# First loop of a graph-attention stack: value product on column strips, scores from fp16 parts, a new opening

**Profile.** How to read it: one execution, slowest core, us unless ns; L and a number is a source line. 1 busy time by engine, 2 the same in 40 slices (tenths; PEclk the granted TensorE clock), 3 DMA queues, 4 the chain that set the end, 5 groups by cost and what they waited for, 6 DMA issues and landing times.

```text
span 1611.5 us, 38683 instructions
## 1 busy us (share of the span) xinstructions
PE 1488.4 (92%) x12390; PEld 1075.7 (67%) x12390; DVE 1290.6 (80%) x4209; ACT 1126.5 (70%) x3247; POOL 462.2 (29%) x318
## 2 busy tenths in 40 slices
PE   4999999999999999899748999999999999999997
PEld 2778888888888887444336666666666666666663
DVE  5899999999989997585126888888888888888886
ACT  2877777878877887243267777777777777777761
POOL 1111121111111120010343543543443453354320
PEclk9999999999999998899979999999999999999999
DMA  3112112221221212668452222222222222222100
GB/s 112 47 66 72 65 65 69 77 75 65 65 65 65 72 54 67 217 206 225 136 163 75 77 74 79 78 72 79 84 67 85 85 72 78 79 78 72 60 21 20
DMA packets 108307, 136.27 MB, mean 85 GB/s; under 512 B 16938, under 2 KB 78410, under 8 KB 107996
## 3 DMA queue, kind: packets, MB, share of 16 engines
q1 hardware_dynamic: 86172, 109.46, 21.3%
q10 hardware_dynamic: 21440, 24.52, 5.0%
q0 software_dynamic: 640, 1.60, 0.3%
HBM read 91.84 MB, written 43.71 MB: 84 GB/s over the span
## 4 chain that ended last, share of the span: by engine, by line
PE 54%; DVE 27%; issue 9%; ACT 5%; DMA 3%; POOL 1%; DVEq 1%; ACTq 0%; POOLq 0%; SPq 0%
PE big L1099 15%; PE work L891 9%; PE big L891 7%; DVE masked L1319 5%; PE big L943 4%; DVE probsT_lo L1253 4%; DVE x L1607 3%; PE big L902 3%; PE big L885 3%; DVE z L1248 2%; DVE stats L1238 2%; PE turn L956 2%; ACT probsT_hi L676 2%; PE work L968 2%; PE turn L1115 2%
## 5 line engine op out<-in xcount | busy, mean ns | idle before, releaser
L711 ACT ACTIVATE probs<-masked,negmax 128x256 f32<-128x256 f32 x512 | 253.9, 510 | 31.1 <-DVE negmax L1319 31.1
L1581 DVE SCALAR_TENSOR_TENSOR acc<-big,coef_low,acc 128x256 f32<-128x256 f32 x448 | 216.6, 484 | 47.9 <-PE big L1099 33.4
L552 POOL TENSOR_TENSOR rstd<-var,minus_half 128x2 f32<-128x2 f32 x96 | 68.0, 708 | 623.3 <-DVE var L1244 623.2
L1319 DVE CUSTOM_DVE_ANT_0 masked<-big,mask_nm 128x256 f32<-128x256 f32 x512 | 186.3, 420 | 31.2 <-issue 11.6
L658 POOL TENSOR_TENSOR wide_masked<-wide,mask_ds 128x1024 f32<-128x1024 f32 x64 | 184.6, 2910 | 19.7 <-issue 9.6
L1253 DVE SCALAR_TENSOR_TENSOR probsT_lo<-turn,probsT_hi 128x512 f16<-128x512 f32 x256 | 164.6, 684 | 15.3 <-ACT probsT_hi L676 14.8
L676 ACT ACTIVATE probsT_hi<-turn 128x512 f16<-128x512 f32 x256 | 139.8, 601 | 21.9 <-PE turn L956 21.8
L1099 PE MATMUL big<-ew_hi,z_hi 128*128 128x512 f16 x512 | 152.9, 380 | 0.4 <-DVE acc L1581 0.3
L1099 PE MATMUL big<-ew_lo,z_hi 128*128 128x512 f16 x512 | 152.7, 380 | 0.0
L1099 PE MATMUL big<-ew_hi,z_lo 128*128 128x512 f16 x512 | 152.7, 380 | 0.0
L943 PE MATMUL big<-kT,qT 32*128 32x256 f32 x1024 | 146.3, 406 | 2.8 <-DVE v_lo L1253 2.3
(11 more groups left out here) (265 smaller groups left out, 3508.7 us busy)
## 6 DMA issues: line engine op xcount, KB each, us to landing
xl_dram<-xl ACTq DMA_DIRECT2D x27, 520.0 KB, 5.2
xl<-xl_dram SPq DMA_DIRECT2D x27, 520.0 KB, 3.6
wide<-asrc_dram SPq DMA_DIRECT2D x27, 512.0 KB, 4.0
x_in<-in_x_dram SPq DMA_DIRECT2D x32, 256.0 KB, 2.7
adj_in<-in_adj_dram SPq DMA_DIRECT2D x32, 256.0 KB, 2.9
x_keep<-in_x_dram SPq DMA_DIRECT2D x32, 256.0 KB, 2.8
x_dram<-x SPq DMA_DIRECT2D x32, 256.0 KB, 2.1
zt_dram<-z2T SPq DMA_DIRECT2D x32, 256.0 KB, 2.0
```

The source lines that it names most:

```text
L711: ins = nc.scalar.activation(probs[u % 2][:, k, :], masked[u % 2][:, k, :], ACT.Exp, bias=negmax[g][:, u, k:k + 1], scale=-1.0, accum_out= ...
L1319: ins = nc.vector.tensor_tensor_reduce(masked[u % 2][:, k, :], big4(0 if u == 0 else 1)[:, k, :], mask_nm[g][:, k % 2, :], -1.0, -2 * MASK ...
L1581: ins = nc.vector.scalar_tensor_tensor(out=acc[cg][:, t, :], in0=bank[t][:, b * D:b * D + D], scalar=coef_low[cg][:, t, 2 * two + b:2 * tw ...
```

**Old kernel.**

| | before |
|---|---|
| measured time, median of three | 1616.2 us |
| the profiled execution's own time | 1613.21 us |
| its span in the profile | 1611.5 us |
| TensorE (PE) busy | 1488.4 us, 92% |
| VectorE (DVE) busy | 1290.6 us, 80% |
| ScalarE (ACT) busy | 1126.5 us, 70% |
| GpSimd (POOL) busy | 462.2 us, 29% |

**Reference program.**

```python
x = x + _L0_gnn_ref(_layernorm(x), adj, Wq, Wk, Wv, Wo)
x = x + _L0_ffn_ref(_layernorm(x), gate_w, experts)
x = x + _L1_gnn_ref(adj, _layernorm(x), ...)
x = x + _L1_ffn_ref(_layernorm(x), ...)

def _L0_gnn_ref(x, adj, Wq, Wk, Wv, Wo):
    q, k, v = heads(x @ Wq), heads(x @ Wk), heads(x @ Wv)
    scores = einsum('bhnd,bhmd->bhnm', q, k) / sqrt(32)
    scores = where(adj.astype(bool)[:, None], scores, -inf)
    attn = softmax(scores, axis=-1)
    out = einsum('bhnm,bhmd->bhnd', attn, v)
    return relu(out.transpose(0, 2, 1, 3).reshape(b, n, d)) @ Wo
```

**Patch.** The scores are made of three fp16 products of high and low parts of queries and keys. Probabilities are kept in fp32, six of eight halves of a graph by ScalarE and two by VectorE. The value product has the values as its stationary operand (128 x 32) and the turned probabilities as the moving one, and its result comes out turned round, one head on each strip of 32 output partitions. The sums' reciprocals are therefore spread to 512 columns, turned by TensorE and multiplied in; the turning of the output is dropped. Several steps change places in the frame. In the opening, loads are reordered, the semaphores' first counts are shared out among the engines, and only the weights of queries and keys are split first.

```diff
-                    for t in range(NT):
-                        for b in range(2):
-                            c, at = (2 * u + b) // HC, (2 * u + b) % HC * DK
-                            ins = nc.tensor.matmul(big[at_big][:, b, t * N:t * N + N],
-                                                   qT[g][at:at + DK, c, t * P:t * P + P], kT[g][at:at + DK, c, :],
-                                                   start=True, stop=True)
+                    for t in range(NT):
+                        for n, (qp, kp) in enumerate(((q_hi, k_hi), (q_hi, k_lo), (q_lo, k_hi))):
+                            for b in range(2):
+                                c, at = (2 * u + b) // HC, (2 * u + b) % HC * DK
+                                ins = nc.tensor.matmul(big[at_big][:, b, t * N:t * N + N],
+                                                       qp[g][at:at + DK, c, t * P:t * P + P], kp[g][at:at + DK, c, :],
...
-                        for pT, v_ in ((probsT_hi, v_hi), (probsT_hi, v_lo), (probsT_lo, v_hi)):
-                            for m in range(NT):
-                                ins = nc.tensor.matmul(work2(g)[:, t, at:at + DK], pT[u % 2][:, k, m, :],
-                                                       v_[g][:, m, at:at + DK], start=(n == 0), stop=(n == 5))
+                def values(c):
+                    for m in range(NT):
+                        for k in range(HC):
+                            u, s = 2 * c + k // 2, k % 2
+                            ins = nc.tensor.matmul(
+                                work2(q)[k * DK:k * DK + DK, c, :].rearrange("p (t n) -> p t n", t=NT),
+                                v1[q][:, m, (HC * c + k) * DK:(HC * c + k) * DK + DK],
+                                probsT1[u][:, 2 * s:2 * s + 2, m, :], start=(m == 0), stop=(m == NT - 1))
+                def turn_sums():
+                    pe.wait_ge(rinv1_ready.sem, rinv1_ready.now(p, q + 1))
+                    for c in range(KD):
+                        for t in range(NT):
+                            ins = nc.tensor.transpose(turned_sums[:, c, t * P:t * P + P],
+                                                      rinv_wide[:, t, c * P:c * P + P], ident[:, :])
...
-                    nc.scalar.activation(probsT_hi[u % 2][:, 2 * h:2 * h + 2, :, :], turned(h),
-                                         ACT.Copy, scale=PROB_SPLIT).then_inc(turn_kept_a.sem, 1)
+            def keep_probs(i, g, u, halves):
+                for h in range(halves):
+                    act.wait_ge(turn_made.sem, turn_made.now(i, 8 * g + 2 * u + h + 1))
+                    nc.scalar.copy(probsT1[u][:, 2 * h:2 * h + 2, :, :], turned(h)).then_inc(turn_kept_a.sem, 1)
...
-                    low_part(lo, turn[h][:, :], hi, PROB_SPLIT).then_inc(turn_kept_v.sem, 1)
+            def keep_probs(i, g, u):
+                v.wait_ge(turn_made.sem, turn_made.now(i, 8 * g + 2 * u + 2))
+                nc.vector.tensor_copy(probsT1[u][:, 2:4, :, :], turned(1)).then_inc(turn_kept_v.sem, 1)
...
-                    link(nc.vector.reciprocal(rinv[q][:, :].rearrange("p (t h) -> p h t", t=NT),
-                                              rowsum[q][:, :].rearrange("p (h t) -> p h t", t=NT)))
+                    nc.vector.reciprocal(rinv_wide[:, :, :].rearrange("p t (h d) -> p (t h) d", d=DK),
+                                         rowsum[q][:, :].unsqueeze(2).broadcast_to([P, NT * NH, DK]))                        .then_inc(rinv1_ready.sem, 1)
+                if has(1):
+                    v.wait_ge(q_kept.sem, q_kept.now(j, h + 1))
+                    low_part(q_lo[h][:, :, :], big4(0)[:, 0:KD, :], q_hi[h][:, :, :], QSCALE / SPLIT)
+                    low_part(k_lo[h][:, :, :], big4(0)[:, KD:2 * KD, :], k_hi[h][:, :, :], 1 / SPLIT)\
...
+                    nc.vector.scalar_tensor_tensor(out=oT[q][:, :, :], in0=work2(q), scalar=0.0,
+                                                   in1=rinvT[:, :, :], op0=ALU.max, op1=ALU.mult).then_inc(oT_ready.sem, 1)
...
+                if opening:
+                    v.wait_ge(weights_in, 2 * 16)
+                    split_weights(0, (wq_sb, wq_hi, wq_lo), (wk_sb, wk_hi, wk_lo))
...
-            for e in events:
-                pool.sem_inc(e.sem, e.n)
+            for e in first_events + later_events[0::4]:
+                pe.sem_inc(e.sem, e.n)
```

More of the change, by code:

```diff
@@ L196, in bass_gnn_ffn_stack @@
         masked = pair("masked", [P, 4, N])
[L197 to L203, removed]
+        q_hi, q_lo, k_hi, k_lo = (pair(s, [P, KD, N], F16) for s in ("q_hi", "q_lo", "k_hi", "k_lo"))
+        v1 = pair("v1", [P, NT, D])
+        probsT1 = [sb(f"probsT1_{u}", [P, 4, NT, P]) for u in range(4)]
+        rinv_wide = sb("rinv_wide", [P, NT, D])
+        rinvT = sb("rinvT", [P, KD, N])
         oT = pair("oT", [P, KD, N])
@@ L386, in bass_gnn_ffn_stack @@
         block = ctx.enter_context(nc.Block())
+        first_events = [vec_link, x_loaded[0], var_ready, rstd_ready, z_ready, z_turned, zT_ready, zT_lo_ready,
+                        adj_loaded[0], mask_ready, x_loaded[1], qk_made]
+        later_events = [e for e in events if e not in first_events]
         def tiles(ap):
@@ L422, in frame @@
                                  z2T[g][:, :, :, :]).then_inc(zt_stored[g].sem, 16)
-            for g in range(2):
-                load(0, g)
-            for dst, src in ((wq_sb, wq), (wk_sb, wk), (wv_sb, wv), (wo_sb, wo)):
+            sp.dma_start(x_in[0][:, :, :], tiles(x[0])).then_inc(x_loaded[0].sem, 16)
+            for dst, src in ((wq_sb, wq), (wk_sb, wk)):
                 sp.dma_start(dst[:, :, :], src.rearrange("(c p) n -> p c n", p=P)).then_inc(weights_in, 16)
-            sp.dma_start(gw_sb[:, :, :], gate_w[0].rearrange("(c p) n -> p c n", p=P)).then_inc(weights_in, 16)
+            sp.dma_start(x_in[1][:, :, :], tiles(x[1])).then_inc(x_loaded[1].sem, 16)
+            sp.dma_start(adj_in[0][:, :, :], tiles(adj[0])).then_inc(adj_loaded[0].sem, 16)
+            sp.dma_start(wv_sb[:, :, :], wv.rearrange("(c p) n -> p c n", p=P)).then_inc(late_weights_in, 16)
+            sp.dma_start(gw_sb[:, :, :], gate_w[0].rearrange("(c p) n -> p c n", p=P)).then_inc(late_weights_in, 16)
+            sp.dma_start(adj_in[1][:, :, :], tiles(adj[1])).then_inc(adj_loaded[1].sem, 16)
+            sp.dma_start(wo_sb[:, :, :], wo.rearrange("(c p) n -> p c n", p=P)).then_inc(late_weights_in, 16)
             sp.dma_start(w1_sb[:, :, :], w1.rearrange("(c p) n -> p c n", p=P)).then_inc(weights1_in, 16)
@@ L535, in _ @@
             pool.wait_ge(s_pool, 3)
[L536 to L541, removed]
             nc.gpsimd.memset(minus_half[:, :], -0.5).then_inc(consts_ready, 1)
+            for e in later_events[3::4]:
+                pool.sem_inc(e.sem, e.n)
             pool.wait_ge(consts_ready, 1)
@@ L569, in _ @@
             frames(frame, pool)
+            nc.gpsimd.iota(chunk_base_i[:, :], pattern=[[TT // CH * P, CH], [0, TOP]], base=0,
+                           channel_multiplier=0).then_inc(s_pool, 1)
+            nc.gpsimd.iota(spare_i[:, :], pattern=[[P, ST]], base=NTOK, channel_multiplier=1).then_inc(s_pool, 1)
+            pool.wait_ge(s_pool, 5)
+            nc.gpsimd.tensor_copy(chunk_base[:, :], chunk_base_i[:, :]).then_inc(s_pool, 1)
+            nc.gpsimd.tensor_copy(spare[:, :], spare_i[:, :]).then_inc(s_pool, 1)
             pool.wait_ge(s_step, BM_COLMAX)
@@ L671, in _ @@
         def _(act):
[L672 to L675, removed]
-                    nc.scalar.activation(probsT_hi[u % 2][:, 2 * h:2 * h + 2, :, :], turned(h),
-                                         ACT.Copy, scale=PROB_SPLIT).then_inc(turn_kept_a.sem, 1)
+            for e in later_events[1::4] + later_events[2::4]:
+                act.sem_inc(e.sem, e.n)
+            def keep_probs(i, g, u, halves):
+                for h in range(halves):
+                    act.wait_ge(turn_made.sem, turn_made.now(i, 8 * g + 2 * u + h + 1))
+                    nc.scalar.copy(probsT1[u][:, 2 * h:2 * h + 2, :, :], turned(h)).then_inc(turn_kept_a.sem, 1)
             def keep_xl(k):
@@ L721, in frame @@
                 if has(-1):
[L722 to L726, removed]
-                if has(0):
+                    keep_probs(p, q, 3, 1)
+                if has(0):
+                    if has(-1):
+                        act.wait_ge(turn_made.sem, turn_made.now(p, 8 * q + 6))
+                    unit_exps(0)
+                    if has(-1):
+                        act.wait_ge(turn_made.sem, turn_made.now(p, 8 * q + 8))
                     unit_exps(1)
@@ L730, in frame @@
                     act.wait_ge(qk_made.sem, qk_made.now(j, h + 1))
[L731 to L735, removed]
+                    nc.scalar.activation(q_hi[h][:, :, :], big4(0)[:, 0:KD, :], ACT.Copy, scale=QSCALE / SPLIT)
+                    nc.scalar.activation(k_hi[h][:, :, :], big4(0)[:, KD:2 * KD, :], ACT.Copy, scale=1 / SPLIT)\
+                        .then_inc(q_kept.sem, 1)
```

(206 more changed lines are left out.)

29 lines of the change are left out of this document (12 added, 17 removed).

**Forecast.** TensorE and VectorE shared the limit before; VectorE was to become it, with frames of 18.4 us. From 1616 us, 22 for the frames and 9 for the opening left 1585 us, range 1558 to 1609.

**Effect.** The kernel now needs 0.91% more time.

The changed kernel took 1630.25 us (median of five, 1627.58 to 1634.96) against 1616.2: over all executions a ratio of 1.0091, with a 95% interval of 1.0068 to 1.0114, so it is slower by about 0.9%. The prediction was 1585 us.

A forecast was written before the change was run, and what follows sets the result against it.

The forecast's parts named there:

- TensorE's gain: In each frame, fp16 score products and fp32 values on four column strips were to save TensorE 1.3 to 2 us.
- The strongest way to slower: Fp32 column strips don't overlap: values take 6.9 us, a frame grows about 3 us, kernel 1700 us; slower overall 0.11.
- VectorE's load: Per frame, 5.8 us leave, 2.4 and a 3.4 us reciprocal come; VectorE stays about 17.3 us busy and becomes the limit.
- I expect frames of 18.4 us: Frames in the loop fall from 19.1 to 18.4 us, 0.7 us over 31 frames, saving 22 us.
- The opening: Before the loop, splitting only query and key weights first brings the first scores, at 28.14 us, some 9 us forward.

**Why the prediction was wrong: the reciprocal's length was priced, its place and the clock were not.**

**Main cause.** The change takes the reciprocal of the softmax sums over 512 columns instead of 16, which holds VectorE for 3.35 us in each of 32 frames. With that one operation made narrow again (0.25 us, and a copy of 0.43 us to spread it) the changed kernel took 1526.3 us instead of 1630.3; the kernel before took 1616.2 us. The rest of the change is worth some 90 us, and the wide reciprocal costs 104.

**TensorE's gain: right.** The forecast was that fp16 scores and fp32 values on column strips save TensorE 1.3 to 2 us a frame. Twelve fp16 score products go through in 0.76 us to the next operation where four fp32 ones took 1.06, and the values take 2.0 us a frame for 2.6: about 1.8 us together. With the narrow reciprocal TensorE's busy time falls from 1488.4 to 1430.7 us, or about 1.8 us in each of 32 frames; the frame is 16.5 us, all of it TensorE's, against 19.1 before with TensorE busy for 18.4. The strongest way to slower that was named, column strips that don't overlap, did not occur: eight fp32 products on four strips take 1.0 us where 0.43 each would be 3.4 us. The Trainium skill's page "TensorE: Matmul & The Clock Gate", section "Why this matters for your kernels", gives 2.38 times for three column tiles; by this trace four give 3.4 times.

**VectorE's load: right.** The forecast had the reciprocal at 3.4 us from two shorter ones, VectorE's busy time unchanged, and VectorE as the new limit. Measured were 3.35 us and 17.75 us a frame. (The forecast gave the unchanged time as 17.3 us; the two frames read before, with 35.21 us, give 17.6.) The Trainium skill's page "VectorE: DVE Perf Modes", section "First, the fixed hardware budget", calls the reciprocal an iterative division with a repeat count of 8; the trace agrees that it is dear for each column, 6.2 ns between 64 and 512 columns ((3347 - 553) / 448), where a copy of 512 columns takes 427 ns in all, 0.83 ns a column.

**The step that failed: "I expect frames of 18.4 us".** It took VectorE's load and its short gaps for the frame's length, as if the engines' work could shift freely, and put a fall of TensorE's clock at nothing without a reason. Where the clock stays up the step nearly holds: 18.75 us with the same reciprocal moved behind the low parts, 18.7 us with TensorE kept at work. But in the change the reciprocal stands ahead of the low parts of queries and keys, for which TensorE waits before it writes the turned reciprocals over their memory. It idled for 1.98 us in each frame, and in most frames its granted clock then fell: 0.55 over the next 3.8 us, so that the projection of the values ran at the 1.2 GHz level. VectorE in turn waited up to 1.7 us for the turned probabilities behind it. The frame became 20.0 us on average in the steady part of the loop, and the one in eight in which the clock stayed up after the same wait took 18.5. Filling the wait with repeated scores alone brought the kernel from 1630.3 to 1600.7 us.

**The sum of a frame.** From 19.1 us before: 2.6 less for the rest of the change (16.5 with the narrow reciprocal), 2.2 more with the wide one while the clock stays up, put down to VectorE as the limit (18.7), 1.3 more for the half clock (20.0). The net is 0.9 us; over the whole loop, its first and last frames included, the trace shows 0.8 us a frame more, where 0.7 us less was forecast.

**The opening: right.** About 9 us were forecast, 8.0 us came: the first scores start at 20.1 us instead of 28.1. The loop took them back and 16 us more by its last frame: 24 us lost over 31 frames, where 22 us were to be gained.

**What stays open.** Why the clock stayed up after the same wait in one frame of eight was not tried. Nor were the opening, the scores and the values run apart from each other; their shares are read from the trace. That VectorE sets the 18.5 to 18.75 us of a frame at the upper clock is argued from its busy time of 17.7 us in all such frames, not shown by a run of its own.

**What to carry to other kernels.**

Before a small vector is spread for a later multiplication, apply the dear operation to the small vector and spread the result: the order was worth 104 us here. When an operation grows on an engine that isn't yet the limit, read which engine waits for what stands behind it in program order, and price that wait with the clock that may follow it, beside the sum of busy times. A run that fills a suspected wait with repeated work shows what the clock is worth.

**What the runs showed of the hardware.**

A wait of 2 us on TensorE was followed by a stretch at a granted clock of 0.55 in seven frames of eight: pairs of fp16 products went from 0.22 to 0.43 us. Three waits of at most 0.68 us in a frame left the clock at 1.00. More work made the kernel faster: 36 needless products a frame, 1.3 us gained. In the kernel before, 3.3 us of added VectorE work cost 6.0 us a frame; a wait of 3.27 us was followed by fp32 scores at 2.08 us for 1.13. Two row strips gave 1.6 times the pace of products of the same width on the full array in fp32 (1.06 us for four against 1.73), and 1.7 times in fp16 (0.76 us for twelve, where one on the full array takes 0.109). Four column strips gave 3.4 times in fp32 (1.0 us for eight, where one on the full array takes 0.43). A reciprocal of 128 x 512 took 3.35 us and one of 128 x 16 0.25 us; the copy that spreads 16 columns to 512 took 0.43 us.
